# A residual addition moved from a TensorE identity product to VectorE, in the skip pass of a graph network kernel

### Which function is being tuned?

```python
def _sage_bn_relu(x, src, dst, Wl, Wr, b, gamma, beta):
    ...
    h = gamma * (h - mu) * jax.lax.rsqrt(var + EPS) + beta
    return jax.nn.relu(h)
...
x = _layernorm(x + _L0_gnn_ref(x, edge_index, L0_gnn_Wl, L0_gnn_Wr, L0_gnn_b, L0_gnn_gamma, L0_gnn_beta), axis=-1)
```

### What does the change do?

VectorE gets a function `add_x`, which adds the input rows to what `back` left in PSUM and writes the sum to a new SBUF buffer `ub` of four halves. `back` keeps only the four turns, now written as transposes. Statistics and both norms read `ub`; a semaphore `k_add` frees the PSUM bank and the input rows; ScalarE's norm waits for the factors (`k_fac`) and no longer for VectorE's norm.

```diff
+            ub = sk("sk_ub", [P, 4, GT, D])
...
                     def fetch(u):
                         at, m, xt, xa = flat[u]
                         if u >= ZR:
-                            sp.wait_ge(k_sum.h, k_sum.at(2 * (u - ZR) + 2))
+                            sp.wait_ge(k_add.h, k_add.at(2 * (u - ZR) + 2))
...
                     def back(q):
-                        u = q // 2
                         pe.wait_ge(k_lift.h, k_lift.at(q + 1))
                         if q >= 4:
-                            pe.wait_ge(k_act.h, k_act.at(q - 3))
-                            pe.wait_ge(k_dve.h, k_dve.at(q - 3))
+                            pe.wait_ge(k_add.h, k_add.at(q - 3))
                         o = total[q % 4]
-                        pe.matmul(o, ident[:, :], xin[:, u % ZR, q % 2 * GT:q % 2 * GT + GT, :].rearrange("p j d -> p (j d)"),
-                                  start=True, stop=False)
                         for j in range(GT):
-                            mm = pe.matmul(o[:, j * D:(j + 1) * D], ht[:, q % 2, j * D:(j + 1) * D], ident[:, :],
-                                           start=False, stop=j == GT - 1)
+                            mm = pe.transpose(o[:, j * D:(j + 1) * D], ht[:, q % 2, j * D:(j + 1) * D], ident[:, :])
                         mm.then_inc(k_sum.h, 1)
...
                     def norm(q):
                         u = q // 2
-                        act.wait_ge(k_dve.h, k_dve.at(q + 1))
+                        act.wait_ge(k_fac.h, k_fac.at(u + 1))
...
-                            ins = act.activation(yo[:, u % OW, g, :], total[q % 4][:, j * D:(j + 1) * D], ACT.Identity,
+                            ins = act.activation(yo[:, u % OW, g, :], ub[:, q % 4, j, :], ACT.Identity,
                                                  bias=mvs[:, u % 2, g, 0:1], scale=mvs[:, u % 2, g, 1:2])
...
+                    def add_x(q):
+                        u = q // 2
+                        dve.wait_ge(k_sum.h, k_sum.at(q + 1))
+                        if q >= 4:
+                            dve.wait_ge(k_act.h, k_act.at(q - 3))
+                            dve.wait_ge(k_dve.h, k_dve.at(q - 3))
+                        x4 = xin[:, u % ZR, q % 2 * GT:q % 2 * GT + GT, :]
+                        dve.tensor_tensor(ub[:, q % 4], total[q % 4].rearrange("p (j d) -> p j d", j=GT), x4, ALU.add)\
+                           .then_inc(k_add.h, 1)
+
                     def stats(q):
                         u = q // 2
-                        dve.wait_ge(k_sum.h, k_sum.at(q + 1))
+                        dve.wait_ge(k_add.h, k_add.at(q + 1))
                         for j in range(GT):
-                            ins = dve.bn_stats(s6[:, u % 2, q % 2 * GT + j, :], total[q % 4][:, j * D:(j + 1) * D])
+                            ins = dve.bn_stats(s6[:, u % 2, q % 2 * GT + j, :], ub[:, q % 4, j, :])
...
-                        dve.tensor_scalar(yo[:, u % OW, g, :], total[q % 4][:, (GT - 1) * D:GT * D], mvs[:, u % 2, g, 1:2],
+                        dve.tensor_scalar(yo[:, u % OW, g, :], ub[:, q % 4, GT - 1, :], mvs[:, u % 2, g, 1:2],
                                           mvs[:, u % 2, g, 0:1], ALU.mult, ALU.add).then_inc(k_dve.h, 1)
...
                         if 1 <= w <= NS:
+                            add_x(2 * w - 1)
                             stats(2 * w - 1)
                             aggregate(2 * w - 1)
...
                         if w < NS:
+                            add_x(2 * w)
                             stats(2 * w)
                             aggregate(2 * w)
```

More of the change, by code:

```diff
@@ L1235, in skip_pass @@
             put_y = [sem(f"put_y{k}") for k in range(OW)]
-            k_turn, k_lift, k_sum, k_stat, k_var, k_std, k_fac, k_act, k_dve = (
-                sem(n) for n in ("k_turn", "k_lift", "k_sum", "k_stat", "k_var", "k_std", "k_fac", "k_act", "k_dve"))
+            k_turn, k_lift, k_sum, k_add, k_var, k_std, k_fac, k_act, k_dve = (
+                sem(n) for n in ("k_turn", "k_lift", "k_sum", "k_add", "k_var", "k_std", "k_fac", "k_act", "k_dve"))
             total = [pair[0][:, 0:GT * D], pair[0][:, GT * D:2 * GT * D], pair[1][:, 0:GT * D], pair[1][:, GT * D:2 * GT * D]]
@@ L1394, in skip_pass @@
             dve_s.base += dve_s.total
-            for s in (k_turn, k_lift, k_sum, k_act, k_dve):
+            for s in (k_turn, k_lift, k_sum, k_add, k_act, k_dve):
                 s.base += 2 * NS
@@ L1402, in skip_pass @@
                 put_y[k].base += 16 * ((NS + OW - 1 - k) // OW)
-            idle.extend([*in_z, *put_y, k_turn, k_lift, k_sum, k_var, k_std, k_fac, k_act, k_dve])
+            idle.extend([*in_z, *put_y, k_turn, k_lift, k_sum, k_add, k_var, k_std, k_fac, k_act, k_dve])
             skip.close()
```

### What does the profiler show before the change?

One profiled execution on the slowest core, in us unless ns is written; L12 is line 12 of the kernel. 1 busy time (PEld: TensorE's weight loads), 2 busy tenths in 40 slices (PEclk: granted clock), 3 DMA queues, 4 the chain that ended last, 5 costly groups with the idle time before them and its releaser, 6 DMA issues. The chain is left out here.

```text
span 13806.0 us, 184949 instructions
## 1 busy us (share of the span) xinstructions
PE 8959.7 (65%) x49289; PEld 6778.8 (49%) x49289; DVE 9086.0 (66%) x29960; ACT 6512.5 (47%) x15432; POOL 7155.3 (52%) x6481
## 2 busy tenths in 40 slices
PE   5663056666667779999999777466644556565830
PEld 5662046656665557777777555344433333333410
DVE  7883268878875567777777544355567768677840
ACT  4441035545546656666666444244445444443333
POOL 7774776656640012222222333376466757575657
PEclk9996577878879999999999888777878889887765
DMA  5552245544548854444444333233245556564632
GB/s 179 187 188 100 83 151 164 162 138 162 163 133 263 261 184 154 155 154 155 154 155 153 121 105 105 74 95 94 77 140 185 165 148 177 147 174 144 176 112 81
DMA packets 1073915, 2042.83 MB, mean 148 GB/s; under 512 B 179270, under 2 KB 338342, under 8 KB 1069182
## 3 DMA queue, kind: packets, MB, share of 16 engines
q1 hardware_dynamic: 891148, 1679.54, 36.6%
q0 software_dynamic: 175680, 347.00, 10.0%
q10 hardware_dynamic: 6066, 4.48, 0.1%
HBM read 1063.76 MB, written 982.31 MB: 148 GB/s over the span
## 5 line engine op out<-in xcount | busy, mean ns | idle before, releaser
L2555 POOL DMA_INDIRECT grows<-gat_tab,new_i x1568 | 1737.3, 1108 | 845.3 <-issue 503.4
L2060 POOL DMA_INDIRECT grows<-tab_y,new_i x784 | 765.3, 976 | 858.0 <-DVEq L2354 465.4
L1567 POOL TENSOR_TENSOR res<-y,norm_rows 128x512 f32<-128x512 f32 x196 | 248.5, 1268 | 1605.6 <-ACT y L1759 1605.6
L2655 PE MATMUL pair<-turn_w,h_b 128*128 128x130 f32 x3144 | 505.5, 310 | 700.7 <-DVE h_b L2834 631.5
L1801 DVE SCALAR_TENSOR_TENSOR hl<-wt 128x512 f32<-128x512 f32 x588 | 525.1, 893 | 585.2 <-ACT wt L1735 585.2
L1759 ACT ACTIVATE y<-uo,mvs 128x128 f32<-128x128 f32 x1568 | 646.9, 485 | 551.8 <-DVE mvs L1869 551.7
L444 POOL TENSOR_TENSOR acc_p<-acc_p,s_out 128x512 f32<-128x512 f32 x392 | 593.1, 1513 | 521.9 <-DVE s_out L847 516.0
L565 PE MATMUL bank<-sage_r,s_ht 128*128 128x128 f32 x4704 | 689.3, 293 | 258.6 <-DVE s_out L847 124.8
L1567 POOL TENSOR_TENSOR res<-yin,norm_rows 128x512 f32<-128x512 f32 x196 | 332.3, 1696 | 999.9 <-DMA yin<-tab_y 997.0
L575 PE MATMUL bank<-ident,s_y 128*128 128x128 f32 x1179 | 269.0, 368 | 887.9 <-ACT s_y L669 886.4
L2373 DVE BATCH_NORM_STATS2 st6e<-pair 128x6 f32<-128x128 f32 x786 | 175.4, 286 | 999.0 <-PE pair L2144 999.0
(11 more groups left out here) (501 smaller groups left out, 30891.0 us busy)
## 6 DMA issues: line engine op xcount, KB each, us to landing
gat_tab<-rows_o SPq DMA_DIRECT2D x776, 260.0 KB, 2.6
gat_tab<-eo SPq DMA_DIRECT2D x392, 260.0 KB, 2.9
spare<-gat_tab SPq DMA_DIRECT2D x392, 260.0 KB
sage_tab<-s_out SPq DMA_DIRECT2D x388, 256.0 KB
spare<-own_x SPq DMA_DIRECT2D x294, 256.0 KB
zin<-sage_tab SPq DMA_DIRECT2D x146, 512.0 KB, 4.5
tab_y<-sk_yo SPq DMA_DIRECT2D x146, 512.0 KB, 7.1
tab_y<-y SPq DMA_DIRECT2D x194, 260.0 KB, 2.3
```

The source lines that it names most:

```text
L1567: pool.tensor_tensor(res[k][:, q % RES[k]], a, bc(b, GT), ALU.add).then_inc(d_res[k].h, 1)
L2060: pool.indirect_dma_start(out=arow[:, c % ring, :], out_offset=None, in_=src_tab[:, :], in_offset=bass.IndirectOffsetOnAxis(ap=new_i[:, c: ...
L2555: pool.indirect_dma_start(out=grows[:, c % ring, :], out_offset=None, in_=tab[:, :], in_offset=bass.IndirectOffsetOnAxis(ap=new_i[:, c:c + ...
L2655: mm = pe.matmul(pair[0][:, at:at + W], h_b[:, b % 4, j * D:(j + 1) * D], turn_w[:, L, :], start=True, stop=True)
```

### How fast was the old version?

| what | value |
|---|---|
| time, median of 3 runs | 13769.23 us (13764.95 to 13772.83) |
| the profiled execution | 13808.33 us, span 13806.0 us |
| PE busy | 8959.7 us, 65% of the span |
| VectorE (DVE) busy | 9086.0 us, 66% |
| ScalarE (ACT) busy | 6512.5 us, 47% |
| GpSimd (POOL) busy | 7155.3 us, 52% |
| DMA, mean over the span | 148 GB/s |
| the skip pass | about 4115 to 5025 us of the span |

### Did it help?

Run time went down by 0.73%.

The kernel after took 13675.28 us (median of 4 runs, 13646.0 to 13679.25) against 13770.4 us (median of 4) for the kernel before: ratio 0.9927, 95% interval 0.991 to 0.9944, that is 77 to 124 us faster; the medians differ by 95 us.

What follows compares the result with a forecast made beforehand. After the change VectorE's work in order was to bound the skip pass: 3.85 plus 1.5 us for additions, less perhaps 0.1, put at 5.3 to 5.45 a unit; 0.55 to 0.6 saved over 148 units gives 13,684 us (13,648 to 13,732).

Steps and rivals of the forecast that it cites:

- bound by one loop of waits, not by a full engine: Skip pass before the change: waits through ScalarE, PE and VectorE set the unit, about 6.0 us.
- the shortened loop: Skip pass, ScalarE norm to next norm: the loop of waits falls from about 6.0 to about 4.95 us a unit.
- the addition at 0.68 us: VectorE in the skip pass: the one addition on the loop costs 0.68 us, about 0.75 with its own semaphore.
- PE's link at about 0.7: PE's back product up to VectorE's statistics: 2.05 us becomes about 0.7, since four transposes take 0.60.
- VectorE in order is then the limit, 5.3 to 5.45: Skip pass after the change: VectorE's work in order, with two more additions, sets the unit at 5.3 to 5.45 us.
- VectorE's work without the additions: VectorE in a skip-pass unit before the change: idle 2.14 of 6.0 us, so it works 3.85.
- less 0.1 for statistics from SBUF: VectorE's statistics in the skip pass: reading SBUF takes perhaps 0.1 us a unit off the 5.35 it needs.
- the saving of 0.55 to 0.6 us a unit: Skip pass: what each of 148 units saves, together about 85 us, giving 13,684 us.
- the lower clock: PE in the skip pass: less busy, it may be granted a lower clock, delaying VectorE by some tenths at most.
- may stretch it: DMA in the skip pass: its work of 5.0 us a unit lies just below VectorE's limit and may stretch it through contention.
- the forecast's links: Loop of the skip pass: PE's shorter work gains 1.35 us a unit, the addition with its semaphore costs about 0.75.
- The rival by which the kernel would be slower: Skip pass: additions cost 0.96 us and PE's clock halves, 6.35 us a unit, 13,820 us; thought unlikely, slower given 0.05.

### Why was the prediction right in its total, and where a step failed?

The forecast was 13,684 us (13,648 to 13,732), from a unit (1024 rows of the skip pass) of 5.3 to 5.45 us; measured were 13675.28 us and 5.43 us. The total held, but by luck in part: two errors met.

The main cause of the outcome: one loop of waits sets the pass, from ScalarE's norm to its batch norm and ReLU (the lift), to PE's turn back, to VectorE's statistics and factors, and back to the norm. The change made it shorter, 6.00 to 5.43 us a unit over 148 units, 84 us of the measured 95. It did so at two links. With only the order of the two norms exchanged in the kernel before, so that ScalarE no longer waits for VectorE's norm, and the identity product left on PE, a unit took 5.58 us and the kernel was 70 us faster. With only the addition moved, and the old wait kept, a unit took 5.71 us and the kernel was 48 us faster. By the unit, the move of the addition, which gave the change its name, is the smaller part.

Right: "bound by one loop of waits, not by a full engine". In the kernel before, the exchange of the two norms took 0.43 us from the unit with PE's work untouched; putting the old wait back into the kernel after delayed ScalarE by 0.39 us and VectorE's addition by as much. Right, nearly in size too: the shortened loop was forecast at about 4.95 us. Its links in the timeline after, with PE at full clock, sum to 1.18 + 0.81 + 0.70 + 0.73 + 1.61 = 5.03, and with the clock kept up and the DMA load cut a unit took 5.01 (VectorE then hardly waited, so loop and VectorE's own order cannot be told apart there). Right: the addition at 0.68 us, 0.75 with its semaphore (measured 687 ns, 0.72 from its start to the statistics), and PE's link at about 0.7 (0.70 at full clock).

Wrong: "VectorE in order is then the limit, 5.3 to 5.45". In the kernel after it was not full: it waited 0.49 us a unit for PE and for stores. The term that was mis-sized is VectorE's work without the additions, taken as 6.0 less the listed idle 2.14, that is 3.85 us. VectorE's whole work, additions included, fits into 5.01 us: with PE kept busy by idle products and seven eighths of the input rows not loaded (so that the sums are of old rows), the unit fell that far. 5.01 less two additions of 0.72 leaves 3.57 at the most. Most of the difference of 0.28 can be seen in the timeline of the kernel before:

```profile
4607.71 1.05 PE L1296 MATMUL pair<-ident,sk_ht 128*128 128x128 f32 x8
...
4608.24 0.41 DVE L1370 TENSOR_SCALAR sk_yo<-pair,sk_mv 128x128 f32<-128x128 f32 x1
...
4608.80 0.89 DVE L1351 BATCH_NORM_STATS2 sk_s<-pair 128x6 f32<-128x128 f32 x4
```

VectorE's norm ended at 4608.65, and the statistics behind it began only 0.15 later, when PE had just finished (4608.76); that gap is not listed as idle. After the change the addition began 0.26 behind the start of that norm, where the statistics had begun 0.56 behind it.

The forecast's arithmetic did not close either: 3.85 + 1.5 is 5.35, less 0.1 for statistics from SBUF 5.25, while the saving of 0.55 to 0.6 us a unit behind the 13,684 takes a unit of 5.4 to 5.45. What lies between has no term in the sum.

Under-sized in turn: the lower clock, "some tenths at most", and DMA, that "may stretch it", for neither of which the sum had a term. Together they cost 5.43 - 5.01 = 0.42 us a unit, about 62 us. The granted clock fell from 1.00 to 0.62 in the pass, so PE's four transposes took 1.11 us in place of 0.66, inside the loop. That is why the moved addition alone brought so little: by the forecast's links it should have brought 1.35 - 0.75 = 0.60 us, but at the low clock PE's link took 1.14 in place of 0.70, which leaves 0.16; the unit of that kernel at the low clock took 5.86, 0.14 under 6.00, and the mean of 5.71 includes units at the full clock. The norms began to wait for the store of their output buffer, 130.6 us over the pass, as DMA rose from 0.83 to 0.91 busy and the store's median landing from 7.0 to 8.8 us. Neither can be had in full alone: the clock restored gave 0.09 us, a pass with 71% of its DMA bytes gave 0.17 (both sizes from one profiled execution each, with totals that overlap those of the kernel after), both together gave 0.42, clear in the totals as well. Thus too much for VectorE and no term for clock and DMA came to nearly the same unit.

The rival by which the kernel would be slower (additions at 0.96 us with a halved clock) found its second condition nearly fulfilled (clock 0.62) and its first not (687 ns).

Why the old order had ScalarE behind VectorE at all: both read the same PSUM bank. The Trainium skill, "PSUM — Partial Sum Buffer", section "PSUM bank collisions raise a hardware error", says that two engines must not touch one bank in the same group of 32 partitions at once, two reads included. The kernels here keep to it by their own waits: where the norms read PSUM one waits for the other, and with the SBUF buffer both start together (4604.35 us). No run here tried two reads at once, so none shows what would come of it.

### What carries over to other kernels?

When no engine is full, write down the loop of waits that closes once a unit, link by link from the timeline, and ask of each edit which link it shortens; a wait between two readers of one PSUM bank can be worth more than the matrix product beside it (here 0.43 us a unit against 0.29), and can be tried first by exchanging their order. Size the engine that would be the next limit from the pitch of its instructions and not from the unit less its listed idle time, as short waits hide in it. Expect the next limits, here clock and DMA, to overlap: taking one away alone shows only a part, so take both away once.

### What did the runs show of the hardware beyond this?

PE, once it did nothing but transposes with waits between them, was granted 0.60 to 0.65 of full speed in the pass, though its records still filled 126 to 129 of 200 us; four extra identity products of 1.06 us in all behind every turn back, needed by nobody, brought 0.97 to 1.00 and a shorter unit: 5.43 to 5.34 us, and with less DMA 5.26 to 5.01. Whether four more transposes would have done the same was not run, so it stays open whether the kind of work or its amount counted.

Reading the same 128 x 128 tile from SBUF in place of PSUM changed VectorE's norm from 394 to 331 ns and ScalarE's from 454 to 483 ns, with opposite signs. The groups of the kernel before, in 4115 to 5025 us:

```profile
L1325 ACT ACTIVATE sk_yo<-pair,sk_mv 128x128 f32<-128x128 f32 x888 | 341.8, 454 | 345.5 <-DVE sk_yo L1370 345.5
...
L1370 DVE TENSOR_SCALAR sk_yo<-pair,sk_mv 128x128 f32<-128x128 f32 x296 | 116.6, 394 | 5.4
```

The Trainium skill, "VectorE: DVE Perf Modes", section "The TRN2 errata — SBUF-src ops pay a fixed extra latency per instruction", gives fixed terms of 58 cycles from SBUF and 120 from PSUM for VectorE at 0.96 GHz, and 224 and 172 for ScalarE at 1.2 GHz; an estimate from these, with the same time per element from either memory, is 65 ns less and 43 ns more. The trace has 63 ns less and 29 ns more, so it agrees in sign for both and closely for VectorE; for ScalarE the measured 29 decides.
